# Cross-attention on one core: v's copies ahead of the PV copy, score banks by phase, softmax sums joined by accumulating DMAs

## Chip, cores and metric

The kernel runs on one core of one Trainium2 chip. The metric is the time of one execution on the device in microseconds (us); lower is better. The other seven cores are idle.

## What is computed

Per batch (8), queries come from x [512 channels, 1024 positions], keys and values from a context of the same shape, 16 heads of 32 channels. The output needs the attention's mean and its standard deviation per query, and scales a normalised x with them:

```python
q = einsum('oc,bct->bot', Wq, x) + bq        # the same for k and v from kv
attn = softmax(where(kv_mask, (q * scale) @ k, -inf))
mean = attn @ v
ex2  = attn @ (v * v)
std  = sqrt(relu(ex2 - mean * mean))
xn   = (x - x.mean(-1)) / sqrt(relu(var(x)) + 1e-5)   # per channel, masked
out  = (xn * std + mean) * mask
```

## The kernel before

Two stages follow each other. `project` (to about 560 us) makes q, k and v with split-precision matmuls and stores them in HBM. `attend` then walks over 32 groups of 4 heads (128 heads in all); groups 3 to 30 are one hardware loop, and the others are written out. The change lies in `attend` alone.

A head has 8 key tiles of 128 keys by 1024 queries and is done in two phases (p = 0, 1) of 4 tiles; each tile has two halves of 512 queries. Every engine has a program of its own, and semaphores alone tie them together, so the order in each engine's program is the order of its work.

- TensorE (`scores`, L830; `products`, L838; `sums`, L851; order in `body`, L865): a phase is 8 score matmuls into three PSUM banks, interleaved with 8 matmuls (`max_job`, L131) that find the score maxima of the head two further on, and then a PV block of 8 products for the phase before. Score tile i may start when the exponential of the tile before it in its bank is done (`bank_of`, `before_in_bank`). At the end of head 0's second phase `sums(g - 1)` adds up the softmax denominators of the group before, over the partitions, with a matmul by ones; it waits until all four totals of that group are there.
- ScalarE (`exp`, L899; order in L948): takes each score half to `probs` by an exponential. Behind the exponentials of a first phase it takes the PV block of the head before out of PSUM (`take_pv`) and then makes vv_sb of the next head, v and v squared (`square_v`). `probs` has two slots, so head j's first exponential waits for the total of head j - 2.
- VectorE (`take_max`, `take_rows`, `add_first`, L983): the maxima, and in each phase the sum of key tiles 0 to 2 for one half of the queries (`first3`, two slots).
- GpSimd (`add_last`, L1079; `total`, L1093; order in `body`, L1123): sums tiles 3 to 7 into `last5` with four passes of 128 x 1024, the last two of a head after the head has ended; a fifth pass adds `first3` and writes `added`, which `sums` reads. Between heads it also does five passes a group for the output: a variance, a product and a sum for x, and two products by the reciprocal of the denominators.
- SyncE issues all DMAs: maxima rows, q, k and v of coming heads, the regrouping of PV results, x and out.

In the last group heads 2 and 3 (`LATE` = 2) are summed on VectorE (`add_late`) alone. The wait that orders all of this is one counter, `totalled`, up by one with each total.

Of the kernel before, what the change touches and what calls it, by code (L numbers as in the profile page):

```python
# [172 lines left out]


TILES_PER_GROUP = 64


def bank_of(i):

    return 1 if i == TILES_PER_GROUP - 1 else i % 3  # L180


def before_in_bank(i):
# [457 lines left out]
def attend(nc, x, out, scratch, sum_rows, recip_rows, norm_ab, mx):  # L641
# [13 lines left out]
    with ExitStack() as ctx:  # L655
# [36 lines left out]
        pv_done = sem("pv_done")  # L692
        first_added = sem("first_added")
        last_added = sem("last_added")
        totalled = sem("totalled")
        regrouped = [sem(f"regrouped{i}") for i in range(GH)]
        late_added = sem("late_added")
        late_total = sem("late_total")
# [42 lines left out]
        def has_head(g, j):  # L741

            return not (is_last(g) and j >= GH)

        def halves():
            return [slice(h * QH, (h + 1) * QH) for h in range(2)]
# [81 lines left out]
        @block.tensor  # L828
        def _(pe):
            def scores(g, j, kt, half):  # L830
                if kt == 0 and half == 0:
                    pe.wait_ge(maxrow_in[j], 64 * (g + 1))
                i = 2 * KT * j + 2 * kt + half
                wait(pe, probs_ready, TILES_PER_GROUP * g + before_in_bank(i) + 1)
                pe.matmul(score[:, bank_of(i), :], k_sb[0:ROWS, j, kt * P:(kt + 1) * P],  # L835
                          q_sb[0:ROWS, j, halves()[half]], start=True, stop=True).then_inc(score_ready, 1)

            def products(g, j, p):  # L838

                head = 4 * g + j  # L840
                pe.wait_ge(probs_ready, 2 * KT * head + 2 * TILES[p][-1] + 2)
                if p == 0:
                    pe.wait_ge(vsq_ready, 2 * (head + 1))
                    wait(pe, pv_taken, head)
                for kt in TILES[p]:
                    for half, cols in enumerate(halves()):
                        mm = pe.matmul(pv[64 * half:64 * half + 64, :], vv_sb[:, j, kt, :],  # L847
                                       probs[:, j % 2, kt, cols], start=(kt == 0), stop=(kt == KT - 1))
                mm.then_inc(pv_done, 1)

            def sums(f, jobs):  # L851

                late = (GH - LATE) if is_last(f) else 0
                pe.wait_ge(totalled, 4 * f + 4 - late)
                wait(pe, late_total, late)
                pe.wait_ge(max_taken, jobs)
                for half, cols in enumerate(halves()):
                    for h in range(GH):  # L860
                        mm = pe.matmul(qk_max[h * HD:(h + 1) * HD, mx.SUM_PAIR, half, :], ones[:, :],  # L861
                                       added[:, h, cols], start=True, stop=True)
                    mm.then_inc(sums_ready, 1)

            def body(g):  # L865
                for j in range(GH):
                    head = 4 * g + j
                    for p in range(PHASES):
                        for n in range(2 * TILES[p][0], 2 * TILES[p][-1] + 2):
                            if n == 2 and j == 1 and exists(g - 1):  # L870
                                pe.wait_ge(sums_taken, 2 * g)
                            if has_head(g, j + 2):
                                mx.max_job(pe, g, j + 2, n)
                            scores(g, j, n // 2, n % 2)
                        if p:
                            products(g, j, p - 1)
                        elif j:
                            products(g, j - 1, PHASES - 1)
                        elif exists(g - 1):
                            products(g - 1, GH - 1, PHASES - 1)  # L880
                        if j == 0 and p == PHASES - 1 and exists(g - 1):
                            sums(g - 1, JOBS * (head + 3))

            over_groups(pe, body)
            products(LAST, GH - 1, PHASES - 1)
            sums(LAST, JOBS * HEADS)

        @block.scalar
        def _(act):
# [9 lines left out]
            def exp(g, j, kt):  # L899
                head = 4 * g + j  # L900
                if kt == 0:
                    wait(act, pv_done, PHASES * (head - 1))
                    late = head - 1 - (4 * LAST + LATE) if is_last(g) else 0
                    wait(act, totalled, head - 1 - max(late, 0))
                    wait(act, late_total, late)
                for half, cols in enumerate(halves()):
                    i = 2 * KT * j + 2 * kt + half
                    act.wait_ge(score_ready, TILES_PER_GROUP * g + i + 1)
                    act.activation(probs[:, j % 2, kt, cols], score[:, bank_of(i), :], ACT.Exp, scale=SCALE  # L909
                                   ).then_inc(probs_ready, 1)  # L910
# [37 lines left out]
            def body(g):  # L948
                for j in range(GH):
                    for p in range(PHASES):  # L950
                        for kt in TILES[p]:
                            exp(g, j, kt)
                        if p == 0 and j == 0 and exists(g - 2):
                            mean_squared(g - 2)
                        if p == 0 and j:
                            take_pv(g, j - 1)
                        if p == 0 and not j and exists(g - 1):
                            take_pv(g - 1, GH - 1)
                        if p == 0 and has_head(g, j + 1):
                            square_v(g, j + 1)  # L960
                        if p == 1 and j == 0 and exists(g - 2):
                            normalise(g - 2)
                            relu(g - 2)
                        if p == 1 and j == 0 and exists(g - 1):
                            take_sums(g - 1)
                        if p == 1 and j == 1 and exists(g - 2):
                            root(g - 2)
# [14 lines left out]
        def _(dve):  # L982
            def add_first(g, j, half):  # L983

                head = 4 * g + j
                cols = halves()[half]
                dve.wait_ge(probs_ready, 2 * KT * head + 6)
                late = head - 1 - (4 * LAST + LATE) if is_last(g) else 0
                if half == 0:
                    wait(dve, totalled, head - 1 - max(late, 0))  # L990
                dve.tensor_reduce(first3[:, j % 2, cols], probs[:, j % 2, 0:3, cols].rearrange("p k q -> p q k"),  # L991
                                  AX_X, ALU.add).then_inc(first_added, 1)

            def add_late(j):

                head, done = 4 * LAST + j, 5 * (j - LATE)
                if j == LATE:
                    dve.wait_ge(totalled, head)
                dve.wait_ge(probs_ready, 2 * KT * head + 10)
                dve.tensor_tensor(last5[:, :], probs[:, j % 2, 3, :], probs[:, j % 2, 4, :], ALU.add  # L1000
                                  ).then_inc(late_added, 1)
# [76 lines left out]
        def _(pool):  # L1078
            def add_last(g, j, n):  # L1079


                head, kt = 4 * g + j, n + 4
                pool.wait_ge(probs_ready, 2 * KT * head + 2 * kt + 2)
                if n == 0:
                    wait(pool, totalled, head)
                    pool.tensor_tensor(last5[:, :], probs[:, j % 2, 3, :], probs[:, j % 2, 4, :], ALU.add  # L1086
                                       ).then_inc(last_added, 1)
                else:
                    pool.wait_ge(last_added, 4 * head + n)
                    pool.tensor_tensor(last5[:, :], last5[:, :], probs[:, j % 2, kt, :], ALU.add  # L1090
                                       ).then_inc(last_added, 1)

            def total(g, j):  # L1093

                head = 4 * g + j
                pool.wait_ge(last_added, 4 * head + 4)
                pool.wait_ge(first_added, 2 * head + 2)
                if j == 0:
                    wait(pool, sums_ready, 2 * g)
                pool.tensor_tensor(added[:, j, :], last5[:, :], first3[:, j % 2, :], ALU.add).then_inc(totalled, 1)  # L1100

            def divide(f):
                pool.wait_ge(recip_in, 64 * (f + 1))
# [19 lines left out]
            def body(g):  # L1123
                for j in range(GH):
                    late = is_last(g) and j >= LATE
                    if j == 0 and exists(g - 1):
                        for n in range(2, 4):
                            add_last(g - 1, GH - 1, n)
                        total(g - 1, GH - 1)
                    if j and not (late and j > LATE):  # L1130
                        for n in range(2, 4):
                            add_last(g, j - 1, n)
                        total(g, j - 1)
                    if j == 0 and exists(g - 2):
                        variance(g - 2)
                    if j == 2 and exists(g - 2):
                        times_std(g - 2)
                        plus_mean(g - 2)
                    if j == 3 and exists(g - 1):
                        divide(g - 1)  # L1140
                    if not late:
                        for n in range(2):
                            add_last(g, j, n)

            over_groups(pool, body)
            variance(LAST - 1)
# [43 lines left out]
```

## Time and profile before

| | us |
|---|---|
| median of 3 runs | 2658.09 (2657.04 to 2658.33) |
| the profiled execution | 2658.92, its span 2657.1 |
| TensorE busy | 2580.2 |
| VectorE busy | 2119.0 |
| GpSimd busy | 1862.4 |
| ScalarE busy | 1620.1 |

The span runs from the first to the last instruction. Engines are named PE (TensorE), DVE (VectorE), ACT (ScalarE), POOL (GpSimd), SP (SyncE); L with a number is a line of the kernel. A matmul row includes the time it takes to drain, so rows overlap with their neighbours. The chain of waits is the work that ended last, followed back; in it, each piece is counted only until the next one begins. The granted clock is the share of 2.4 GHz that TensorE is given. All 16 DMA engines together are the base of DMA shares.

### The profile page before, as it was taken

The numbers are of one execution on the slowest core, as the hardware profiler recorded it, in microseconds if no ns is written. First come the engines' busy times: TensorE is split into PE (matmuls) and PEld (weight loads), VectorE is DVE, ScalarE is ACT, GpSimd is POOL, SyncE is SP. The second block draws the span as 40 slices with busy tenths as digits, with TensorE's granted clock in tenths as the row PEclk, the third lists the DMA queues.
The fourth block names the chain that finished last, engine by engine and source line by source line (L and its number), as shares of the span: only waits on it lengthen the run. The fifth ranks groups of instructions, "written<-read, shape, count | busy, mean of one in ns | idle before, by whom it ended". The sixth has DMA issues, their size and how long they took to land.

```text
span 2657.1 us, 46851 instructions
## 1 busy us (share of the span) xinstructions
PE 2580.2 (97%) x11008; PEld 1428.8 (54%) x11008; DVE 2119.0 (80%) x3336; ACT 1620.1 (61%) x2983; POOL 1862.4 (70%) x791
## 2 busy tenths in 40 slices
PE   7999999989999999999999999999999999999994
PEld 5888888754444444444444444444444444444441
DVE  6555555568888888888888888888888888888884
ACT  4333333235766776676676677677767766777764
POOL 1000000027899999999999999999999998999991
PEclk9999999989999999999999999999999999999997
DMA  7666666632343333333333333333333333333332
GB/s 249 230 230 224 225 225 233 202 95 74 97 104 98 97 104 97 97 105 106 99 104 96 97 101 104 101 100 100 100 99 98 105 100 97 96 96 97 102 78 73
DMA packets 220422, 327.75 MB, mean 123 GB/s; under 512 B 90400, under 2 KB 140576, under 8 KB 220384
## 3 DMA queue, kind: packets, MB, share of 16 engines
q1 hardware_dynamic: 220384, 327.29, 42.0%
q8 instruction: 18, 0.29, 0.0%
q14 instruction: 20, 0.16, 0.0%
HBM read 190.58 MB, written 101.97 MB: 110 GB/s over the span
## 4 chain that ended last, share of the span: by engine, by line
PE 71%; ACT 3%; issue 3%; DMA 1%; DVE 0%; POOL 0%; ACTq 0%; SPq 0%; POOLq 0%; DVEq 0%
PE pv L847 34%; PE score L835 18%; PE qk_max L139 17%; ACT probs L909 3%; PE qk_max L861 2%; DMA recip<-recip_rows 0%; ACT vv_sb L897 0%; ACT vv_sb L896 0%; DMA recip_rows<-recip_m 0%; ACT L943 0%; POOLq L655 0%; DMA v_sb_<-v_rows 0%; SPq L786 0%; POOL mean_ L1107 0%; POOL sq L1108 0%
## 5 line engine op out<-in xcount | busy, mean ns | idle before, releaser
L149 DVE TENSOR_REDUCE maxima<-qk_max 128x1 f32<-128x512 f32 x2048 | 1249.9, 682 | 216.2 <-PE qk_max L139 216.1
L909 ACT ACTIVATE probs<-score 128x512 f32<-128x512 f32 x2048 | 1030.3, 622 | 239.9 <-PE score L835 235.2
L847 PE MATMUL pv<-probs,vv_sb 128*64 128x512 f32 x4096 | 938.2, 600 | 0.0
L1090 POOL TENSOR_TENSOR last<-last,probs 128x1024 f32<-128x1024 f32 x378 | 900.0, 2381 | 32.4
L835 PE MATMUL score<-q_sb,k_sb 99*128 99x512 f32 x2048 | 843.7, 413 | 13.1 <-ACT probs L909 11.9
L139 PE MATMUL qk_max<-k_sb,q_sb 97*128 97x512 f32 x2048 | 837.8, 410 | 9.8 <-PEq L209 6.8
L1086 POOL TENSOR_TENSOR last<-probs 128x1024 f32<-128x1024 f32 x126 | 299.6, 2378 | 681.9 <-ACT probs L909 681.9
L847 PEld LDWEIGHTS pv<-probs,vv_sb 128*64 128x64 f32 x4096 | 271.8, 137 | 514.7 <-issue 470.9
L139 PEld LDWEIGHTS qk_max<-k_sb,q_sb 97*128 97x128 f32 x2048 | 389.4, 190 | 268.7 <-issue 213.7
L835 PEld LDWEIGHTS score<-q_sb,k_sb 99*128 99x128 f32 x2048 | 387.2, 189 | 252.5 <-ACT probs L909 204.9
L991 DVE TENSOR_REDUCE first<-probs 128x512 f32<-128x1536 f32 x256 | 484.3, 1892 | 16.6 <-ACT probs L909 16.6
L1100 POOL TENSOR_TENSOR added<-last,first 128x1024 f32<-128x1024 f32 x126 | 298.8, 2371 | 22.0 <-POOL last L1090 20.7
L916 ACT ACTIVATE pv_sb<-pv 128x512 f32<-128x512 f32 x128 | 76.6, 599 | 338.3 <-PE pv L847 338.3
L406 ACT ACTIVATE out_hi<-proj,bqk 128x512 fp32r<-128x512 f32 x128 | 88.0, 688 | 273.8 <-PE proj L594 250.6
L594 PE MATMUL proj<-in_hi,w_hi 128*128 128x512 f32 x512 | 201.3, 393 | 19.5 <-DVE in_lo L463 17.2
L489 DVE SCALAR_TENSOR_TENSOR out_lo<-proj,bqk,out_hi 128x512 fp32r<-128x512 f32 x128 | 95.7, 749 | 150.6 <-ACT out_hi L406 150.5
L594 PE MATMUL proj<-in_hi,w_lo 128*128 128x512 f32 x512 | 201.0, 393 | 0.0
L594 PE MATMUL proj<-in_lo,w_hi 128*128 128x512 f32 x512 | 200.8, 392 | 0.0
L594 PEld LDWEIGHTS proj<-in_hi,w_hi 128*128 128x128 f32 x512 | 97.1, 190 | 40.6 <-issue 19.3
L497 DVE TENSOR_TENSOR v_sb<-proj,bv_sb 128x512 f32<-128x512 f32 x64 | 44.3, 692 | 86.2 <-PE proj L594 72.0
L594 PEld LDWEIGHTS proj<-in_lo,w_hi 128*128 128x128 f32 x512 | 97.2, 190 | 20.3
L594 PEld LDWEIGHTS proj<-in_hi,w_lo 128*128 128x128 f32 x512 | 97.1, 190 | 20.5
(73 smaller groups left out, 1680.3 us busy)
## 6 DMA issues: line engine op xcount, KB each, us to landing
q_sb<-q_hi SPq DMA_DIRECT2D x256, 128.0 KB
k_sb<-k_hi SPq DMA_DIRECT2D x256, 128.0 KB
raw<-x SPq DMA_DIRECT2D x32, 512.0 KB, 6.6
raw<-kv SPq DMA_DIRECT2D x32, 512.0 KB, 3.3
q_hi<-out_hi SPq DMA_DIRECT2D x32, 512.0 KB, 2.7
q_lo<-out_lo SPq DMA_DIRECT2D x32, 512.0 KB, 4.0
k_hi<-out_hi SPq DMA_DIRECT2D x32, 512.0 KB, 2.7
k_lo<-out_lo SPq DMA_DIRECT2D x32, 512.0 KB, 3.5
```

The lines of the kernel that those rows point to most:

```text
L139: pe.matmul(self.qk_max[:, (t + 1) % 2, half, :], self.q_sb[0:self.MAX_ROW, s, t * P:(t + 1) * P], self.k_sb[0:self.MAX_ROW, s, cols], sta ...
L149: dve.tensor_reduce(self.maxima[:, at:at + 1], self.qk_max[:, (n // 2 + 1) % 2, n % 2, :], AX_X, ALU.max).then_inc(self.max_taken, 1)
L406: act.activation(out_hi[:, o % 2, half * HALF:(half + 1) * HALF], ps[t % BANKS][:, :], ACT.Identity, bias=bqk[:, n, o:o + 1]).then_inc(out ...
L489: dve.scalar_tensor_tensor(out_lo[:, o % 2, cols], ps[t % BANKS][:, :], bqk[:, n, o:o + 1], out_hi[:, o % 2, cols].bitcast(F32), ALU.add, ...
L594: mm = pe.matmul(ps[t % BANKS][:, :], lhsT, rhs, start=(n == 0), stop=(n == len(pairs) - 1))
L835: pe.matmul(score[:, bank_of(i), :], k_sb[0:ROWS, j, kt * P:(kt + 1) * P], q_sb[0:ROWS, j, halves()[half]], start=True, stop=True).then_in ...
L847: mm = pe.matmul(pv[64 * half:64 * half + 64, :], vv_sb[:, j, kt, :], probs[:, j % 2, kt, cols], start=(kt == 0), stop=(kt == KT - 1))
L909: act.activation(probs[:, j % 2, kt, cols], score[:, bank_of(i), :], ACT.Exp, scale=SCALE).then_inc(probs_ready, 1)
L991: dve.tensor_reduce(first3[:, j % 2, cols], probs[:, j % 2, 0:3, cols].rearrange("p k q -> p q k"), AX_X, ALU.add).then_inc(first_added, 1)
L1086: pool.tensor_tensor(last5[:, :], probs[:, j % 2, 3, :], probs[:, j % 2, 4, :], ALU.add).then_inc(last_added, 1)
L1090: pool.tensor_tensor(last5[:, :], last5[:, :], probs[:, j % 2, kt, :], ALU.add).then_inc(last_added, 1)
L1100: pool.tensor_tensor(added[:, j, :], last5[:, :], first3[:, j % 2, :], ALU.add).then_inc(totalled, 1)
```

## The change

Three things change, all in `attend`.

1. On ScalarE, `square_v` of the next head moves ahead of `take_pv`. The bank of a score tile is its number within the phase, modulo 3, so a phase uses 0, 1, 2, 0, 1, 2, 0, 1 and the next one starts at 0 again; the exception for the last tile of a group goes.
2. For heads 1 to 3 of a group (heads 0, and the late heads, stay as they were) VectorE sums tiles 0 and 1, and GpSimd tiles 2 to 6, with four passes, straight into `added`. Tile 7 is added to `first3` by an accumulating DMA that GpSimd issues when all exponentials and both VectorE halves are there (`join_last_tile`), and `first3` is added to `added` by a second one (`total`), which waits for the first to land. The fifth pass of these heads goes.
3. One counter `totalled` becomes four, one for each head of a group, in steps of 16, and every wait names the head it needs (`wait_total`). On GpSimd the join is issued between the passes for tiles 5 and 6, and the total behind the first pass of the next head; the products by the reciprocal come behind that total, and the second pass of the head behind them.

```diff
+TILES_PER_PHASE = 8
 def bank_of(i):
-    return 1 if i == TILES_PER_GROUP - 1 else i % 3
+    return i % TILES_PER_PHASE % 3
...
+        def wait_total(eng, g, j):
+            gg, s = g + j // GH, j % GH
+            if is_last(gg) and s >= LATE:
+                eng.wait_ge(late_total, s - LATE + 1)
+            elif exists(gg):
+                eng.wait_ge(totalled[s], 16 * (gg + 1))
...
 def sums (TensorE)
-                pe.wait_ge(totalled, 4 * f + 4 - late)
-                wait(pe, late_total, late)
+                for j in range(GH):
+                    wait_total(pe, f, j)
...
 def exp (ScalarE), kt == 0
-                    wait(act, totalled, head - 1 - max(late, 0))
-                    wait(act, late_total, late)
+                    wait_total(act, g, j - 2)
...
 order on ScalarE
+                        if p == 0 and has_head(g, j + 1):
+                            square_v(g, j + 1)
                         if p == 0 and j:
                             take_pv(g, j - 1)
                         if p == 0 and not j and exists(g - 1):
                             take_pv(g - 1, GH - 1)
-                        if p == 0 and has_head(g, j + 1):
-                            square_v(g, j + 1)
...
 def add_first (VectorE)
+                tiles = 3 if j == 0 or (is_last(g) and j >= LATE) else 2
+                dve.wait_ge(probs_ready, 2 * KT * head + 2 * tiles)
+                if half == 0 and not (is_last(g) and j - 2 >= LATE):
+                    wait_total(dve, g, j - 2)
-                dve.tensor_reduce(first3[:, j % 2, cols], probs[:, j % 2, 0:3, cols]...
+                dve.tensor_reduce(first3[:, j % 2, cols], probs[:, j % 2, 0:tiles, cols]...
...
 def add_last (GpSimd)
-                head, kt = 4 * g + j, n + 4
+                head, kt = 4 * g + j, n + (4 if j == 0 else 3)
+                to = added[:, j, :] if j else last5[:, :]
                 pool.wait_ge(probs_ready, 2 * KT * head + 2 * kt + 2)
                 if n == 0:
-                    wait(pool, totalled, head)
-                    pool.tensor_tensor(last5[:, :], probs[:, j % 2, 3, :], probs[:, j % 2, 4, :], ALU.add
+                    if j:
+                        wait(pool, sums_ready, 2 * g)
+                    else:
+                        wait_total(pool, g - 1, 0)
+                    pool.tensor_tensor(to, probs[:, j % 2, kt - 1, :], probs[:, j % 2, kt, :], ALU.add
...
+            def join_last_tile(g, j):
+                head = 4 * g + j
+                pool.wait_ge(probs_ready, 2 * KT * head + 2 * KT)
+                settled_wait(pool, first_added, 2 * head + 2)
+                pool.dma_start(first3[:, j % 2, :], probs[:, j % 2, KT - 1, :], accum_op=ALU.add).then_inc(joined, 16)
...
 def total (GpSimd)
                 pool.wait_ge(last_added, 4 * head + 4)
-                pool.wait_ge(first_added, 2 * head + 2)
                 if j == 0:
+                    pool.wait_ge(first_added, 2 * head + 2)
                     wait(pool, sums_ready, 2 * g)
-                pool.tensor_tensor(added[:, j, :], last5[:, :], first3[:, j % 2, :], ALU.add).then_inc(totalled, 1)
+                    pool.tensor_tensor(added[:, 0, :], last5[:, :], first3[:, 0, :], ALU.add
+                                       ).then_inc(totalled[0], 16)
+                else:
+                    settled_wait(pool, joined, 16 * (3 * g + j))
+                    pool.dma_start(added[:, j, :], first3[:, j % 2, :], accum_op=ALU.add).then_inc(totalled[j], 16)
...
 order on GpSimd, head j of group g (before: the head that ended; carried: it has work left)
+                    if carried:
+                        add_last(gg, before, 2)
+                        if before:
+                            join_last_tile(gg, before)
+                        add_last(gg, before, 3)
+                        if not before:
+                            total(gg, before)
                     if j == 0 and exists(g - 2):
                         variance(g - 2)
                     if j == 2 and exists(g - 2):
                         times_std(g - 2)
                         plus_mean(g - 2)
+                    if not late:
+                        add_last(g, j, 0)
+                    if carried and before:
+                        total(gg, before)
                     if j == 3 and exists(g - 1):
                         divide(g - 1)
                     if not late:
-                        for n in range(2):
-                            add_last(g, j, n)
+                        add_last(g, j, 1)
```

## Rows read from the trace of the kernel before

**Rows 1.** Page, part 1: busy us, share of the span, instructions of each engine

```profile
PE 2580.2 (97%) x11008; PEld 1428.8 (54%) x11008; DVE 2119.0 (80%) x3336; ACT 1620.1 (61%) x2983; POOL 1862.4 (70%) x791
```

**Rows 2.** Windows: length, PE, PEld, DVE, ACT, POOL busy (instructions), clock, DMA share, GB/s

```profile
1000.00:1500.00 500.00, 497.76 (x2126) 241.56 (x2126) 441.93 (x716) 349.78 (x668) 461.56 (x195) 1.00 0.38 101
```

**Rows 3.** Chain of waits: start us, us, what; all PV blocks of one group, row sums

```profile
646.01 1.85 PE qk_max L861 x16
...
1410.87 3.58 PE pv L847 x16
...
1420.24 3.58 PE pv L847 x16
...
1428.07 3.58 PE pv L847 x16
...
1435.85 3.58 PE pv L847 x16
...
1443.67 3.58 PE pv L847 x16
...
1451.20 3.58 PE pv L847 x16
...
1459.52 3.58 PE pv L847 x16
...
1467.04 3.58 PE pv L847 x16
...
1474.95 3.58 PE pv L847 x16
1478.54 1.85 PE qk_max L861 x16
...
2567.64 1.85 PE qk_max L861 x16
```

**Rows 4.** Timeline of ACT: start us, us, instruction, in brackets idle before and releaser

```profile
1423.87 0.60 ACT L916 ACTIVATE pv_sb<-pv 128x512 f32<-128x512 f32 x1 [2.84 <-PE pv L847]
...
1424.98 4.00 ACT L909 ACTIVATE probs<-score 128x512 f32<-128x512 f32 x8
...
1432.76 4.00 ACT L909 ACTIVATE probs<-score 128x512 f32<-128x512 f32 x8
...
1463.81 4.03 ACT L909 ACTIVATE probs<-score 128x512 f32<-128x512 f32 x8 [3.65 <-PE score L835]
```

**Rows 5.** Timeline of PE around the end of the group, the same columns

```profile
1459.01 0.51 PE L835 MATMUL score<-q_sb,k_sb 99*128 99x512 f32 x1 [0.23 <-ACT probs L909]
...
1463.03 0.50 PE L139 MATMUL qk_max<-k_sb,q_sb 97*128 97x512 f32 x1
```

**Rows 6.** Timeline of POOL in the same group: head 1's passes, head 3's total

```profile
1426.13 2.39 POOL L1086 TENSOR_TENSOR last<-probs 128x1024 f32<-128x1024 f32 x1 [3.04 <-ACT probs L909]
1428.60 7.30 POOL L1090 TENSOR_TENSOR last<-last,probs 128x1024 f32<-128x1024 f32 x3
...
1470.11 2.40 POOL L1100 TENSOR_TENSOR added<-last,first 128x1024 f32<-128x1024 f32 x1 [0.17 <-POOL last L1090]
```

**Rows 7.** Timeline of DVE: the second half of head 1's first three tiles

```profile
1429.83 1.88 DVE L991 TENSOR_REDUCE first<-probs 128x512 f32<-128x1536 f32 x1
```

**Rows 8.** DMA issues, count, KB each, median us to landing; one issue on SyncE

```profile
raw<-x SPq DMA_DIRECT2D x32, 512.0 KB, 6.6
...
out<-x_sb SPq DMA_DIRECT2D x16, 512.0 KB, 3.0
...
recip_rows<-recip_m SPq DMA_DIRECT2D x15, 16.0 KB, 1.8
...
1452.45 0.38 SPq L796 DMA_DIRECT2D out<-x_sb  x1
```

**Rows 9.** Last group: a window of PE (busy, clock, DMA), its PV block

```profile
2597.00:2598.00 1.00, 1.00 (x3) 0.50 0.55 225
...
2597.10 4.97 PE L847 MATMUL pv<-probs,vv_sb 128*64 128x512 f32 x16
```

More of the change, by code:

```diff
@@ L694, in attend @@
         last_added = sem("last_added")
-        totalled = sem("totalled")
+        joined = sem("joined")
+        totalled = [sem(f"totalled{i}") for i in range(GH)]
         regrouped = [sem(f"regrouped{i}") for i in range(GH)]
@@ L851, in sums @@
             def sums(f, jobs):
-                late = (GH - LATE) if is_last(f) else 0
-                pe.wait_ge(totalled, 4 * f + 4 - late)
-                wait(pe, late_total, late)
+                for j in range(GH):
+                    wait_total(pe, f, j)
                 pe.wait_ge(max_taken, jobs)
@@ L902, in exp @@
                     wait(act, pv_done, PHASES * (head - 1))
-                    late = head - 1 - (4 * LAST + LATE) if is_last(g) else 0
-                    wait(act, totalled, head - 1 - max(late, 0))
-                    wait(act, late_total, late)
+                    wait_total(act, g, j - 2)
                 for half, cols in enumerate(halves()):
@@ L986, in add_first @@
                 cols = halves()[half]
[L987 to L991, printed above, removed]
+                tiles = 3 if j == 0 or (is_last(g) and j >= LATE) else 2
+                dve.wait_ge(probs_ready, 2 * KT * head + 2 * tiles)
+                if half == 0 and not (is_last(g) and j - 2 >= LATE):
+                    wait_total(dve, g, j - 2)
+                dve.tensor_reduce(first3[:, j % 2, cols], probs[:, j % 2, 0:tiles, cols].rearrange("p k q -> p q k"),
                                   AX_X, ALU.add).then_inc(first_added, 1)
@@ L997, in add_late @@
                 if j == LATE:
-                    dve.wait_ge(totalled, head)
+                    wait_total(dve, LAST, 0)
                 dve.wait_ge(probs_ready, 2 * KT * head + 10)
@@ L1089, in add_last @@
                     pool.wait_ge(last_added, 4 * head + n)
-                    pool.tensor_tensor(last5[:, :], last5[:, :], probs[:, j % 2, kt, :], ALU.add
-                                       ).then_inc(last_added, 1)
+                    pool.tensor_tensor(to, to, probs[:, j % 2, kt, :], ALU.add).then_inc(last_added, 1)
+            def join_last_tile(g, j):
[3 more added lines that the diff above has]
+                pool.dma_start(first3[:, j % 2, :], probs[:, j % 2, KT - 1, :], accum_op=ALU.add).then_inc(joined, 16)
             def total(g, j):
@@ L1125, in body @@
                     late = is_last(g) and j >= LATE
[L1126 to L1133, printed above, removed]
+                    gg, before = (g, j - 1) if j else (g - 1, GH - 1)
+                    carried = (exists(g - 1) if j == 0 else not (late and j > LATE))
+                    if carried:
[5 more added lines that the diff above has]
+                            total(gg, before)
                     if j == 0 and exists(g - 2):
```

## Prediction

> **What bounds the kernel now.** I read the engine totals first, then the stage windows, then the chain that ended last, and only then single engines. The totals give TensorE 97% of the span [rows 1]; in the attention stage the windows give it 497.8 of 500 us at the full granted clock, with GpSimd at 461.6 and VectorE at 441.9 [rows 2]. Busy is not the same as at its peak, since a matmul that starts late is drawn with its neighbour's tail over the gap. So the chain is the view that counts. From one start of a PV block to the next it shows the eight phases of a group [rows 3], in us:
>
> head 1: 7.52 (9.37 less the 1.85 of the row sums), 7.83; head 2: 7.78, 7.82; head 3: 7.53, 8.32; next head 0: 7.52, 7.91. Together 64.08.
>
> Row sums stand at 646.01 and, 30 groups on, at 2567.64, so a group is 64.05 on average [rows 3]: what is read in this one holds for all. The undisturbed phase is 7.52, and 8 x 7.52 + 1.85 = 62.01 is TensorE's own floor. The 2.07 above it lies nearly all in second phases: 0.31 + 0.30 + 0.80 + 0.39 = 1.80; the other 0.26 is in head 2's first.
>
> Why second phases: ScalarE waits for the PV block, copies it (0.60), then makes v's two copies, and only then starts the exponentials. In head 1 they start at 1424.98, where the phase began with the end of the PV block at 1420.24 + 3.58 = 1423.82 [rows 3, 4], 1.16 earlier; in an undisturbed phase the lag is 1463.81 - 1463.03 = 0.78 [rows 4, 5]. With three score banks, 0.38 of lateness comes back as 0.31 on TensorE. In the last phase the 64th score tile shares bank 1 with the tile two before it, and TensorE is seen waiting for that exponential (the idle 0.23 behind an already stretched row at 1459.01) [rows 5]. The 0.26 in head 2 comes from the square root and its two table loads: exponentials follow at once at 1432.76, 1.11 behind the phase that began at 1428.07 + 3.58 = 1431.65 [rows 3, 4].
>
> **The change, part by part.** *v's copies first, banks by phase.* The copies now run while ScalarE would wait for the PV block; their inputs were loaded heads earlier. Only the 0.60 copy of PV is left in front, and it ends before the first score tile of the phase (at a lag of 0.78) can be taken. The new bank order is 0,1,2 within each phase, so every tile has its predecessor three back; where two phases meet the predecessor is two back, but a 3.58 PV block lies between. The gain is 1.80 a group, 31 groups: 56 us. The 0.26 in head 2 stays, because the square root ends as late after the PV start as before. A group then lasts 62.28. What is late next must be looked for among the waits that the rest of the change adds.
>
> *VectorE adds two tiles in place of three, heads 1 to 3.* 1.88 [rows 7] becomes about 1.3 by the ratio of elements, twice a head. TensorE waits for nothing but exponentials in the steady stretch, so this alone gives nothing; it is hidden either way by VectorE's idle time.
>
> *GpSimd.* Heads 1 to 3 lose one pass (the final add) of 2.4 [rows 6]: 7.2 a group. Six DMA issues come in. The trace has no DMA issued by GpSimd: the nearest row is SyncE's issue of a transfer of that size, 0.38 [rows 8]; at most I allow a whole pass, 2.4. I take 1.0, nearer to the first. Is there room? GpSimd is held at tile 4 of head 1 (now a wait of 3.04, [rows 6]) and again at tile 4 of the next head 0. Between these lie six phases, 6 x 7.52 + 0.26 = 45.4, and in them 16 passes of 2.41 = 38.6 (three dependent adds take 7.30, [rows 6]), about 0.7 of waiting for VectorE's second half at the first join, and five issues. That leaves 6.1, or 1.2 an issue. At 1.0 it just fits; every 0.1 above 1.2 adds 0.5 to each group.
>
> *The two accumulating DMAs.* This is the term that decides. Call A the time from the issue to the landing of one, 512 KB. Before, head 3's total was finished at 1470.11 + 2.40 = 1472.51 [rows 6], 6.0 ahead of the row sums of 1478.54 [rows 3] that wait for it. Now its last DMA stands behind the next head 0's first pass on GpSimd, and for head 0 that pass needs tile 4, the first of the second phase. Counted from the start of that phase: exponentials from 0.78, two of them at a pace of (4.03 - 0.62) / 7 = 0.49, the second done at 0.78 + 0.49 + 0.62 = 1.89; the pass ends at 1.89 + 2.4 = 4.3. The row sums would start 7.52 after the phase. So the DMA has 3.2 to land, however idle GpSimd is, and TensorE stands still for A - 3.2 in each group; ScalarE's first exponential of head 1 waits for the same semaphore. Behind the waiting row sums, TensorE has all of head 1 queued.
>
> Head 1's total has a second limit. Its join goes out when head 2 begins; one issue and four passes follow (last tile, times std, plus mean, head 2's first pass), 1.0 + 9.6 = 10.6, and head 3's exponentials want it at 15.3 + 0.8 + 0.3 = 16.4. It has 5.8. Head 2's has over 8. A join must land within about 6 as well, else GpSimd itself waits at the total.
>
> A is in no row. Below, a plain 512 KB transfer lands in 3.0; above, one of the same size in the busy projection stage takes 6.6 [rows 8]. A 16 KB one takes 1.8 [rows 8], so 512 KB of data are some 1.2. An accumulating transfer must read its destination too: 1.8 + 2 x 1.2 = 4.2 on an idle queue. The DMA engines are 0.38 busy on average here [rows 2], which stretches 2.4 to 2.4 / 0.62 = 3.9 and A to 5.7. I take 5.4, and 3.0 to 6.6 for the range, with a tail above for an adder slower than the copy. The stall is then 5.4 - 3.2 = 2.2.
>
> The Trainium skill ("DMA: Bandwidth & Descriptors", section "Anatomy of one DMA — SWDGE (gpsimd) path") gives a transfer issued from GpSimd about 2.0 us and its bytes at 436 GB/s, an estimate of 3.2 for 512 KB. No row here shows such a transfer; by that rule there would be no stall, which is the first rival below.
>
> *TensorE's clock.* A stall of this kind is not only its own length. In the last group, after a score phase thinned by waits, the granted clock fell to 0.50 (1.2 GHz), and the PV block took 4.97 [rows 9] where an undisturbed one is 3.58. That is 1.4 for a fall. I count it in one group of three: 0.45.
>
> *Small edits.* TensorE waits on four semaphores where it waited on one: 0 to 0.1 a group, issued while the PV block still runs; if that cover went it would be the 0.1. ScalarE and VectorE have as many waits as before, or fewer. The last group's late heads stay on VectorE.
>
> **The sum.** -1.80 + 2.2 + 0.45 = +0.85 a group, 31 groups: +26 us. The profiled execution took 2658.92 (span 2657.1), the median is 2658.09, 0.03% apart; on the median it makes 2684, say 2685.
>
> **Rivals.** (1) *The DMAs land in time.* If A is 3.2 or less, nothing stalls and 2658 - 56 = 2602 is left; it is faster than now up to A = 4.8 (a stall of 1.6, too short, I assume, to bring the clock down often). For it speaks the 3.0 of the plain transfer; against it the second read and queues that are 0.38 busy. It decides at A = 5.0. Chance 0.33. (2) *Gain and stall cancel*, A between 4.8 and 5.1: 2653 to 2663. Chance 0.10. (3) *GpSimd or a slow adder becomes the bound.* At A = 8: stall 4.8 before the row sums, 2.2 before head 3's exponentials, less 1.8: +5.2 a group, 2819. At an issue of 1.8 us: 5 x 0.6 = 3.0 more than the forecast, 2778. For it speaks that GpSimd has only 1.2 an issue; against it that the passes in front of each wait leave a join some 6 us. Chance 0.17. (4) *The reordering doesn't give what it says*, because ScalarE is late for another reason: then the stall stands alone, +2.65 a group, 2740; the undisturbed lag of 0.78 speaks against it. It is held within the forecast's case and its range.
>
> **How the numbers follow.** Forecast 0.40, around 2685, its own range 2664 to 2745; rivals 0.33, 0.10, 0.17. The forecast and rival 3 are slower: 0.57; rival 1 is faster: 0.33; rival 2 is the same, within 0.2%, about what a measurement of this kernel can tell from no change: 0.10. The range runs from rival 1's end, 2603, to 2800, which leaves out the worst half of rival 3 and little else.
>
> **What would show it.** Right: second phases of 7.5 in the chain; PV-to-PV of head 0's second phase into head 1's first longer than 9.37, with the row sums waiting for an accumulating DMA; that DMA issued about 4.3 after the phase began and landing 5 or more later. Wrong: landings below 4.8 with row sums that start at once (rival 1), or gaps on GpSimd in front of the totals, and a GpSimd that is late at tile 4 of head 0 (rival 3). If second phases stay near 7.8, the first step is wrong.

## Result and profile after

| | before, us | after, us |
|---|---|---|
| median | 2657.99 | 2689.12 (2688.28 to 2691.08) |
| span of the profiled execution | 2657.1 | 2688.0 |
| TensorE busy | 2580.2 | 2544.8 |
| GpSimd busy | 1862.4 | 1799.4 |

The ratio is 1.0119, interval [1.0101, 1.0136]: slower by 31 us. The stretches in which the time was lost show in TensorE's timeline over one group (start us, us, instruction, in brackets idle before and releaser; it answers to [rows 3]):

```profile
1418.61 0.50 PE L139 MATMUL qk_max<-k_sb,q_sb 97*128 97x512 f32 x1
...
1422.54 3.65 PE L857 MATMUL pv<-probs,vv_sb 128*64 128x512 f32 x16
1428.45 1.92 PE L870 MATMUL qk_max<-added,ones 128*32 128x512 f32 x16 [2.25 <-DMA added<-first]
...
1441.77 3.65 PE L857 MATMUL pv<-probs,vv_sb 128*64 128x512 f32 x16
1449.43 3.65 PE L857 MATMUL pv<-probs,vv_sb 128*64 128x512 f32 x16
1456.95 3.65 PE L857 MATMUL pv<-probs,vv_sb 128*64 128x512 f32 x16
1464.97 3.65 PE L857 MATMUL pv<-probs,vv_sb 128*64 128x512 f32 x16
1472.50 3.65 PE L857 MATMUL pv<-probs,vv_sb 128*64 128x512 f32 x16
1480.02 3.65 PE L857 MATMUL pv<-probs,vv_sb 128*64 128x512 f32 x16
1487.54 3.65 PE L857 MATMUL pv<-probs,vv_sb 128*64 128x512 f32 x16
1493.52 1.92 PE L870 MATMUL qk_max<-added,ones 128*32 128x512 f32 x16 [2.32 <-DMA added<-first]
```

Every second phase is now 7.52 to 7.53 (1480.02 to 1487.54, for one). What is left above that is 7.66 in head 2's first phase, 8.02 in head 3's first, and the row sums, which stand idle for 2.25 on a DMA that was not there before. From row sums to row sums it is 65.07. Over 30 groups (chain of waits, answering to the first and last of [rows 3]) it is (2602.55 - 644.50) / 30 = 65.27 against 64.05; the middle row is the DMA in front of the row sums at 1428.45:

```profile
644.50 2.91 PE qk_max L870 x16
...
1422.96 5.26 DMA added<-first
...
2602.55 1.92 PE qk_max L870 x16
```

That is 37 us over the 30 groups. Before and behind them the changed kernel is 5.5 us shorter: the first row sums stand at 644.50 for 646.01, and from the last ones to the end of the span it is 85.5 for 89.5. So 31 are left.

GpSimd's timeline of the same group tells where that DMA stands, and answers to [rows 6]:

```profile
1420.62 2.39 POOL L1096 TENSOR_TENSOR last<-probs 128x1024 f32<-128x1024 f32 x1 [0.87 <-ACT probs L916]
1422.96 0.88 POOL L1120 DMA_DIRECT2D added<-first  x1
...
1445.66 0.87 POOL L1107 DMA_DIRECT2D first<-probs  x1 [0.97 <-DVE first L998]
1446.27 2.69 POOL L1100 TENSOR_TENSOR added<-added,probs 128x1024 f32<-128x1024 f32 x1
1448.63 2.65 POOL L1137 TENSOR_TENSOR x_sb<-x_sb,std 128x1024 f32<-128x1024 f32 x1
1451.41 2.36 POOL L1141 TENSOR_TENSOR x_sb<-x_sb,mean_ 128x1024 f32<-128x1024 f32 x1
1453.73 2.39 POOL L1096 TENSOR_TENSOR added<-probs 128x1024 f32<-128x1024 f32 x1
1456.08 0.86 POOL L1120 DMA_DIRECT2D added<-first  x1
```

GpSimd waits 0.87 for head 0's key tile 4, does the pass, and issues head 3's total at 1422.96, 4.35 after the phase began at 1418.61. It lands 5.3 later, at 1428.22, and the row sums follow 0.23 after that. Head 1's total, issued at 1456.08, is what head 3's exponentials wait for (ScalarE's timeline; its idle time here is about 3.5 when it waits for nothing but scores):

```profile
1461.94 4.03 ACT L916 ACTIVATE probs<-score 128x512 f32<-128x512 f32 x8 [4.12 <-DMA added<-first]
```

Over the whole run, the second DMA's view by source line gives the waits in us and times, and its landing; the page gives the medians of both (KB each, us), which answer to [rows 8]:

```profile
  PE qk_max L870: 74.8, 31
  ACT probs L916: 64.6, 16
...
DMA to landing us min/median/max: 5.1/5.7/7.0
```

```profile
first<-probs POOLq DMA_DIRECT2D x94, 512.0 KB, 6.1
added<-first POOLq DMA_DIRECT2D x94, 512.0 KB, 5.7
```

The row sums wait in all 31 groups, 74.8 / 31 = 2.41 each. The view puts the lateness of head 3's exponentials down to this DMA in 16 groups; in TensorE's timeline head 3's first phase is longer than 7.52 in 29 of 30 groups (7.61 to 8.47), by 0.41 on average over the 30.

### The profile page after: what moved, and what is told of

It is laid out like the page before. It is cut to its first block, busy times and chain, and to the rows that moved or that the text cites. A ratio compares the mean times of both kernels' runs of the same rounds, so it can differ in the third digit from the quotient of the medians.

```text
span 2688.0 us, 47379 instructions
## 1 busy us (share of the span) xinstructions
PE 2544.8 (95%) x11008; PEld 1463.2 (54%) x11008; DVE 1993.2 (74%) x3336; ACT 1629.8 (61%) x2983; POOL 1799.4 (67%) x885
## 4 chain that ended last, share of the span: by engine, by line
PE 52%; DMA 10%; issue 5%; ACT 4%; POOL 4%; DVE 3%; POOLq 0%; ACTq 0%; SPq 0%; DVEq 0%
PE pv L857 23%; PE qk_max L139 14%; PE score L845 13%; DMA added<-first 9%; ACT probs L916 4%; PE qk_max L870 2%; DVE maxima L149 2%; POOL added L1100 2%; POOL x_sb L1137 1%; DVE first L998 1%; POOL added L1096 1%; DMA recip<-recip_rows 0%; DMA first<-probs 0%; POOL mean_ L1127 0%; POOL last L1096 0%
## 5 line engine op out<-in xcount | busy, mean ns | idle before, releaser
L845 PE MATMUL score<-q_sb,k_sb 99*128 99x512 f32 x2048 | 823.4, 403 | 6.3 <-ACT probs L916 5.5
L1100 POOL TENSOR_TENSOR added<-added,probs 128x1024 f32<-128x1024 f32 x282 | 714.6, 2534 | 84.6 <-ACT probs L916 76.6
L1096 POOL TENSOR_TENSOR last<-probs 128x1024 f32<-128x1024 f32 x32 | 76.6, 2393 | 603.6 <-ACT probs L916 603.6
L998 DVE TENSOR_REDUCE first<-probs 128x512 f32<-128x1024 f32 (+1 forms) x256 | 357.6, 1397 | 14.6 <-ACT probs L916 14.4
L1096 POOL TENSOR_TENSOR added<-probs 128x1024 f32<-128x1024 f32 x94 | 223.0, 2373 | 85.1 <-ACT probs L916 85.1
L1100 POOL TENSOR_TENSOR last<-last,probs 128x1024 f32<-128x1024 f32 x96 | 235.7, 2455 | 5.7
L870 PE MATMUL qk_max<-added,ones 128*32 128x512 f32 x512 | 64.6, 623 | 75.8 <-DMA added<-first 74.8
L929 ACT ACTIVATE sum_sb<-qk_max 128x512 f32<-128x512 f32 x64 | 38.1, 597 | 145.8 <-PE qk_max L870 145.8
```

The source lines that it names most:

```text
L1096: pool.tensor_tensor(to, probs[:, j % 2, kt - 1, :], probs[:, j % 2, kt, :], ALU.add).then_inc(last_added, 1)
L1100: pool.tensor_tensor(to, to, probs[:, j % 2, kt, :], ALU.add).then_inc(last_added, 1)
```

## Experiments

Ratios are to the kernel before, run on the same chip. A group's share is the difference over 31.

**The first part alone.** The kernel before with `square_v` ahead of `take_pv`, and `bank_of` by phase.

> The kernel before with the first part alone: v's copies ahead of the PV copy, and banks by phase; the sums stay on VectorE and GpSimd with the one counter. Theory (this part gives its whole 1.8 us a group, and the landing of head 3's second accumulating DMA takes it back): all phases 7.5 except head 2's first, a group of 62.2 us, 2602 us in all. Rival (the reordering gives little, because ScalarE or GpSimd is late for another reason): 2640 to 2658.

Measured 2596.14, ratio 0.9772 [0.9755, 0.9788]: 60 us faster, 1.94 a group (1.89 by the chain between the first and the last row sums, 62.17 for 64.05). TensorE shows no idle time in the windows (columns as in [rows 2]):

```profile
1000.00:1500.00 500.00, 500.00 (x2190) 259.03 (x2187) 456.07 (x740) 359.00 (x681) 476.66 (x203) 1.00 0.39 103
```

So the first part brings all that was counted on, and the rest of the change takes back 93 us, 3.0 a group. GpSimd, with the old sums, had room for the faster group. This is the fastest version found.

**Its halves.** The order alone, then the banks alone:

> The kernel before with v's copies ahead of the PV copy and nothing else; the old banks. Theory: second phases of 7.5, but the last one of a group still holds its last score tile for the exponential two before it, 0.2 us; a group of 62.35 us, 2600 to 2603 us. Rival (most of the 0.8 us of the last phase is due to the bank): a group of 62.7, 2612 or more.

> The kernel before with banks by phase and nothing else. Theory: the last phase of a group falls from 8.3 to the 7.83 of the other second phases, 0.5 us a group, 2641 us. Rival (the bank order gives nothing, or costs at phase borders where two tiles in a row now have their predecessor two back): 2655 or more.

Measured 2607.06 (0.981 [0.979, 0.9829]) and 2639.86 (0.9931 [0.9914, 0.9947]). The order is worth 50 us, the banks 18; the two overlap in the last phase of a group and make 60 together. That phase is 8.32 before, 7.89 with the order alone, 7.82 with the banks alone and 7.52 with both, by the chain of waits. So with the order alone it keeps 0.37, more than the 0.2 expected, and 2607 lies between theory and rival.

**The second part alone.** The changed kernel with the old order and banks.

> The changed kernel with the first part undone: PV copy ahead of v's copies, and the old bank order; the sums go through the accumulating DMAs. Theory (the parts add up, +2.3 a group for the wait at the row sums): a group of 66.4 us, 2730 us. Rival (the order on ScalarE does not matter once the DMAs set the pace): 2689, as with both parts.

Measured 2785.38, ratio 1.0483 [1.0466, 1.0501], 55 us above what adding the parts gave. The order of ScalarE does matter, but the parts don't add up. TensorE's clock is the missing term. Its timeline at the row sums, two windows there (columns as in [rows 9]), and the row sums by source line (min/median/max ns):

```profile
1466.01 3.33 PE L870 MATMUL qk_max<-added,ones 128*32 128x512 f32 x16 [2.74 <-DMA added<-first]
...
1464.00:1468.00 4.00, 1.99 (x12) 0.68 0.47 107
...
1466.00:1467.00 1.00, 0.99 (x8) 0.50 0.42 103
...
L870 PE MATMUL qk_max<-added,ones x480: 589/1061/1063, 647.6 to 2628.7; 128*32 128x512 f32 x160
```

Behind the idle time of 2.7 the granted clock is at its lower level (0.50, 1.2 GHz), and most row sums run at 1061 ns a matmul instead of 590. In the changed kernel the same view shows that as the exception:

```profile
L870 PE MATMUL qk_max<-added,ones x512: 589/592/1061, 644.5 to 2656.4; 128*32 128x512 f32 x171
...
1100.00:1160.00 60.00, 58.24 (x247) 0.97 0.63 143
```

Between 620 and 2600 us, four windows of 60 us have 0.97, the others 1.00.

**The same with head 3's total early.**

```diff
+                    if j == 0 and carried:
+                        total(gg, before)
                     if not late:
                         add_last(g, j, 0)
-                    if carried and before:
+                    if j and carried and before:
                         total(gg, before)
```

> The kernel with the new sums but the old order on ScalarE and the old banks (2785), with head 3's second accumulating DMA issued ahead of head 0's first pass. Theory (in the 2785 run the wait at the row sums, 2.6 us, brings TensorE's clock down once a group, and both go together): the wait goes, row sums take 1.85 to 1.92 instead of 3.3, the clock stays at 1.00, a group of 64.1 to 64.5 us, 2656 to 2668 us. Rival (the clock falls because score waits thin the work, whatever the stall): row sums or the phase behind them still slow, 2700 or more.

Measured 2657.78, ratio 1.0002 [0.9992, 1.0011]; the windows between 640 and 2500 all have a clock of 1.00, and no row sum is slow:

```profile
L870 PE MATMUL qk_max<-added,ones x512: 589/592/617, 645.5 to 2623.8; 128*32 128x512 f32 x171
```

One DMA moved by one pass takes away 128 us: the wait and the slow clock go together. It also shows what the new sums give once nothing waits for that DMA: nothing, as TensorE waited for no sum before.

**The changed kernel with head 3's total early.** The same diff on the changed kernel.

> The changed kernel, with head 3's second accumulating DMA issued ahead of the next head 0's first pass instead of behind it; no other instruction moves. Theory (the row sums wait for the landing, and the issue is tied to key tile 4 of head 0): the DMA goes out some 2.5 us earlier, the wait at the row sums shrinks from 2.4 to 0.3 or less, a group of 62.3 to 63 us, 2605 to 2625 us. Rival (GpSimd as a whole is too slow, so that every wait at its end comes back elsewhere): no less than 2675.

Measured 2615.1, ratio 0.9846 [0.983, 0.9862], as the theory has it: 74 of the 93 us were this wait, with its clock falls. The total that holds the row sums was tied to head 0's key tile 4. What is left above 2596 are two waits: head 3's first phase, still up to 8.45, and row sums that wait in some groups (1000 to 2000 us: total, times, longest):

```profile
PE qk_max L870 <- DMA added<-first: 4.9, 8, 1.9
```

**Half the bytes; no reading of the destination.** Both DMAs cut to 512 queries; then both as plain copies (without `accum_op`).

> The changed kernel with both accumulating DMAs cut to the first 512 of 1024 queries; the other half of tile 7 and of VectorE's sums is left out of the denominators. Theory (the time to landing, 5.6 us for 512 KB, sets the wait): the landing falls to some 4.0 us, the wait at the row sums from 2.4 to 0.8, the wait of head 3's exponentials goes, a group of 63.1 us, 2625 us. Rival (issue, semaphores and GpSimd's order cost the time, not the bytes): the landing falls by under 0.5 us and the time stays above 2670.

> The changed kernel with both DMAs of a head as plain copies, still issued by GpSimd and of the same 512 KB: they overwrite where they should add, so parts of the denominators are left out. Theory (an accumulating DMA is long because it reads its destination too): the landing falls from 5.6 to 3.7 to 4.3 us, the wait at the row sums to about 1 us, 2620 to 2640 us. Rival (the path through GpSimd's queue is slow whatever it moves): the landing stays above 5, the time above 2670.

Measured 2635.77 (0.9921 [0.9904, 0.9938]) and 2627.76 (0.9889 [0.9872, 0.9905]). The landings, first for the half size, then for the plain copies:

```profile
added<-first POOLq DMA_DIRECT2D x47, 256.0 KB, 3.8
first<-probs POOLq DMA_DIRECT2D x47, 256.0 KB, 4.3
```

```profile
first<-probs POOLq DMA_DIRECT2D x47, 512.0 KB, 3.3
added<-first POOLq DMA_DIRECT2D x47, 512.0 KB, 3.9
```

These are medians over all heads. The DMA that the row sums wait for, head 3's total, shows in the chain of waits, here in one group at half size and in one with plain copies:

```profile
1466.04 4.30 DMA added<-first
```

```profile
1460.14 3.87 DMA added<-first
```

In the median of its 30 or 31 groups it lands in 5.37 in the changed kernel (5.16 to 5.78), 4.34 at half size and 3.90 as a plain copy. So half of the bytes are worth 1.0 there (1.9 over all heads), and plain copies 1.5 (1.8 over all heads). A plain copy reads no destination and adds nothing, and its issue takes 0.57 on GpSimd for 0.87; which of these makes the difference, no run separates. The half size came out 11 us above the forecast: its row sums still wait 1.27 (20.4 us in 16 groups), not 0.8, because the DMA that holds them gained 1.0 and not the 1.6 expected.

**Heads 1's and 3's totals early.** On top of the early total of head 3, the two output passes of head 2 go behind head 1's total.

> The changed kernel with head 3's second accumulating DMA issued ahead of head 0's first pass (as in the run before that did this alone, 2615) and head 1's issued ahead of the two output passes of head 2 instead of behind them. Theory (what is left in that run above 2596 is head 3's exponentials waiting for head 1's landing, in most groups): this wait goes, a group of 62.2 to 62.4 us, 2597 to 2603 us, no faster than the first part alone, since TensorE has no other wait to give back. Rival (the accumulating DMAs cost TensorE something else, by traffic or by slower GpSimd passes): it stays at 2610 or more.

Measured 2640.77, ratio 0.9932 [0.9916, 0.9949]: slower than without this move, and the theory's number fails. Head 3's exponentials wait no longer, but the row sums do again (waits over 1000 to 2000 us: total, times, longest), and GpSimd's timeline shows why:

```profile
PE qk_max L870 <- DMA added<-first: 22.6, 16, 2.7
```

```profile
1367.75 2.35 POOL L1096 TENSOR_TENSOR added<-probs 128x1024 f32<-128x1024 f32 x1 [1.52 <-ACT probs L916]
1370.04 0.86 POOL L1120 DMA_DIRECT2D added<-first  x1
...
1387.11 0.87 POOL L1120 DMA_DIRECT2D added<-first  x1 [0.91 <-DMA first<-probs]
```

The first pass of head 2, now ahead of the output passes, waits 1.52 for its key tile, and head 2's total 0.91 for its join. GpSimd makes up neither, so head 3's join goes out later (1397.45, 4.6 after head 0 begins, for 3.1 in a group of the run before) and the row sums pay. Two runs test this by giving GpSimd 2.4 us a group (output passes on half of their columns):

> The run with heads 1's and 3's totals issued early (2641), with the two output passes over x on GpSimd cut to the first 512 of 1024 columns, so that x's second half is left unscaled in all groups but the last ones: 2.4 us less for GpSimd in a group. Theory (GpSimd has almost no room: the earlier total made it wait 1.5 us for head 2's tile and 0.9 for a join, so that head 3's join went out 1.8 us later and the row sums waited again): with the room back, head 3's DMA lands in time, a group of 62.2 to 62.5 us, 2597 to 2606 us. Rival (the traffic of the accumulating DMAs or the order alone holds TensorE up): 2630 or more.

> The changed kernel (2689) with the same two output passes cut to 512 columns and nothing else. Theory (head 3's DMA is tied to key tile 4 of head 0, not to GpSimd's load): the wait at the row sums stays at 2.3 us; only the wait for head 1's landing (0.5 us in half of the groups) goes, 2668 to 2678 us. Rival (GpSimd's load is what the changed kernel is bound by): the wait at the row sums goes with it, 2630 or less.

Measured 2597.64 (0.9774 [0.9758, 0.979]) and 2681.17 (1.0088 [1.0071, 1.0105]). With that room the early totals cost nothing, and the traffic of the accumulating DMAs, all of it still there, holds nothing up. The changed kernel, given the same room, stays slow, its row sums waiting as before (1000 to 2000 us):

```profile
PE qk_max L870 <- DMA added<-first: 34.7, 15, 2.6
```

So GpSimd's load is what limits a repair of the changed kernel, and not what makes its row sums wait. The load does make head 1's total late: with the room, head 3's first phase is 7.52 in every group (PV blocks in TensorE's timeline):

```profile
1455.62 3.65 PE L857 MATMUL pv<-probs,vv_sb 128*64 128x512 f32 x16
1463.14 3.65 PE L857 MATMUL pv<-probs,vv_sb 128*64 128x512 f32 x16
```

That is 12 us in all, of which the time shows 8, 3 less than the least that was forecast: six windows of 60 us have a clock of 0.97 where four had, some 3 us, and the ends of the stage are 3 us longer.

## Why the prediction held, point by point

- *The first part, -1.80 a group, 56 us:* -1.94, 60 us; -1.89 between the row sums, as the chain has it. The copy of PV fits into the lag, and second phases are 7.52. Head 2's first phase was said to keep its 0.26; it kept 0.14.
- *The new sums on VectorE and GpSimd give nothing by themselves:* shown, by the early total on the old order, 2657.78 (64.11 a group for 64.05).
- *A DMA issued 4.3 into the phase, with 3.2 to land:* issued at 4.35. The term that decides, A, was put at 5.4; for the DMA that the row sums wait for it is 5.37, for all heads 5.7. The stall was 2.2, measured 2.41: the 0.23 from the landing to the first row sum is the difference, and the prediction had put it at nothing. How A was made up is another matter: 1.8 fixed and 2 x 1.2 for the bytes, stretched to 3.9, fits the median of all heads, where half of the bytes gave 1.9, and not the DMA that decides, where they gave 1.0. That its 5.4 came out so close is in part luck.
- *The rule of the Trainium skill* ("DMA: Bandwidth & Descriptors", "Anatomy of one DMA — SWDGE (gpsimd) path"), an estimate of 3.2 for 512 KB, is near the plain copies (3.3 and 3.9) and not the accumulating ones (5.4 to 6.1). Rival 1 rested on the plain price; at 3.3 to 3.9 it was indeed faster than before (2627.76).
- *Clock, 0.45 a group, one in three:* mis-sized. Four of the windows dip, and a group with a dip is some 1.4 to 1.9 longer from PV block to PV block across the row sums (13.3 to 13.7, where the others take about 11.85), so 0.22. The price of a fall was about right, the frequency too high. With the old order (2785) it is 1.5 a group: 68.24 for 64.11, less the wait of 2.64.
- *Head 1's total has room, 5.8 against 5.4:* this step missed. The join goes out 0.3 after head 2 begins (1445.35, the end of the PV block at 1441.77) and the total 10.4 after that, near the 10.6 forecast. This DMA lands in 5.7, and ScalarE starts on it at 1461.94, 16.6 after head 2's begin, where the exponentials would start at 16.0 (the prediction had 16.1, with 0.26 kept in head 2's first phase). Of the 0.3 of tolerance that the limit granted, about 0.1 was there: 0.6 late is 0.50 lost (8.02 for 7.52). It comes to 0.41 a group, a term that the forecast had at nothing.
- *An issue at 1.0, room for 1.2:* 0.87. The next pass's row begins 0.6 after that of the issue and overlaps it, so this row is 0.3 longer (2.69 for 2.36) and the pass is not: from the issue at 1445.66 to the end of the second pass behind it (1451.28) it is 5.62, an issue and two passes of 2.37. It fitted, with 0.87 of waiting left at head 0's tile 4, and the early totals showed how little that is.

Measured terms, a group between the first and the last row sums: -1.89 + 2.41 + 0.07 (row sums 1.92 for 1.85) + 0.41 + 0.22 = 1.22, which is 65.27 for 64.05, or 37 us in 30 groups; the ends of the stage give back 5.5, which makes 31. The forecast had 0.85 a group, 26 us. The mechanism was right in its main part, the wait of the row sums for a DMA issued behind head 0's first pass. That the total came within 5 us owes something to luck: head 1's total (0.41) and 0.2 of the stall were missing, the clock was 0.23 too dear, and the 5.5 us at the ends were in no term.

## What to carry to other kernels

When a computed sum is handed to a DMA, price the landing at the consumer, not the engine time it frees: three passes of 2.4 a group came off GpSimd, which nothing had waited for, and 2.4 were lost where TensorE waits. Look at what the issue stands behind in its queue; one pass earlier was worth 74 us here. And try the parts of a change singly: the first one alone is 60 us faster, and the second hid it.

## What was not expected

A stall may cost more than its length: with the old order 2.7 us of waiting per group became 4 (128 us in all) because TensorE's clock fell nearly every time, while waits of 2.2 to 2.7 in the changed kernel, where the phases before them are denser, left it up in 27 of 31 groups. Why the clock spared the one and not the other has not been tried further; the length of the wait alone does not tell, as waits of 2.29 and 2.26 in the changed kernel were followed by a fall and one of 2.65 was not.
